# Front of a gated delta-rule attention kernel reordered: key norms first, key products shared between VectorE and GpSimd, channel-outermost query-key sums

**Profile.** How to read it: one execution, slowest core, us unless ns; L and a number is a source line. 1 busy time by engine, 2 the same in 40 slices (tenths; PEclk the granted TensorE clock), 3 DMA queues, 4 the chain that set the end, 5 groups by cost and what they waited for, 6 DMA issues and landing times.

```text
span 337.9 us, 5516 instructions
## 1 busy us (share of the span) xinstructions
PE 284.4 (84%) x1444; PEld 200.1 (59%) x1444; DVE 255.2 (76%) x709; ACT 194.7 (58%) x562; POOL 231.1 (68%) x329
## 2 busy tenths in 40 slices
PE   6899989599799479998999871269899999898883
PEld 5344535335462366556576650269899988887663
DVE  3755989999999999999999698829755655455205
ACT  1469869710733424665663699647677765655324
POOL 2535099694999999999994424576777777777600
PEclk9999999969959769997979785559999999999999
DMA  6344532420000150010114632211112111222174
GB/s 199 71 138 118 176 113 69 135 64 0 0 1 0 29 142 19 16 32 0 35 31 93 228 147 63 62 47 49 54 49 52 58 47 50 51 55 53 48 250 125
DMA packets 34695, 25.07 MB, mean 74 GB/s; under 512 B 12880, under 2 KB 32336, under 8 KB 34544
## 3 DMA queue, kind: packets, MB, share of 16 engines
q1 hardware_dynamic: 30432, 19.17, 19.4%
q0 software_dynamic: 2592, 5.38, 6.0%
q10 hardware_dynamic: 1648, 0.27, 0.6%
HBM read 15.70 MB, written 9.11 MB: 73 GB/s over the span
## 4 chain that ended last, share of the span: by engine, by line
DVE 38%; PE 14%; POOL 13%; issue 10%; DMA 3%; ACT 2%; DVEq 0%; POOLq 0%; SPq 0%; ACTq 0%
DVE banks L1204 7%; POOL expert_rows L1001 7%; PE banks L1619 7%; DVE banks L1186 7%; POOL us L993 6%; DVE outer L1195 4%; DVE ring L1172 3%; PE banks L1629 3%; PE banks L1671 2%; DVE banks L1150 1%; DVE ring L1145 1%; DVE slots_buf L1328 1%; DMA gateT<-expert_rows 1%; DVE x_all L1271 1%; DVE banks L1128 1%
## 5 line engine op out<-in xcount | busy, mean ns | idle before, releaser
L1551 PE MATMUL banks<-slots_buf,ident 128*128 128x256 f32 (+3 forms) x236 | 58.7, 396 | 8.9 <-POOL slots_buf L109 8.7
L1619 PE MATMUL banks<-states 128*128 128x128 f32 (+1 forms) x468 | 61.0, 282 | 0.0
L1551 PEld LDWEIGHTS banks<-slots_buf,ident 128*128 128x128 f32 x236 | 40.1, 206 | 28.2 <-POOL slots_buf L109 11.6
L1619 PEld LDWEIGHTS banks<-states 128*128 128x128 f32 (+1 forms) x468 | 55.9, 188 | 0.5 <-DVE slots_buf L1361 0.2
L993 POOL DMA_INDIRECT us<-expert_inputs,src x39 | 37.8, 969 | 15.3 <-issue 11.0
L1001 POOL DMA_INDIRECT expert_rows<-wx,dest x39 | 38.4, 985 | 12.9 <-issue 10.7
L1361 DVE TENSOR_TENSOR slots_buf<-slots_buf,banks 128x384 f32<-128x384 f32 x39 | 21.6, 554 | 31.0 <-ACT slots_buf L766 30.9
L1481 PE MATMUL banks<-front 128*128 128x512 f32 x96 | 42.8, 595 | 0.7 <-ACT front L547 0.7
L109 POOL TENSOR_TENSOR slots_buf<-states,qn 128x256 f32<-128x256 f32 x59 | 37.6, 680 | 1.0 <-ACT states L676 0.9
L766 ACT ACTIVATE slots_buf<-banks 128x384 f32<-128x384 f32 x39 | 19.1, 490 | 32.2 <-PE banks L1619 32.2
L1444 PE MATMUL banks<-slots_buf,ident 128*128 128x448 f32 (+1 forms) x64 | 33.9, 704 | 3.9 <-ACT rn L512 3.4
(11 more groups left out here) (258 smaller groups left out, 564.2 us busy)
## 6 DMA issues: line engine op xcount, KB each, us to landing
qkv_scratch<-qs SPq DMA_DIRECT2D x12, 256.0 KB, 2.3
raw<-qkv_scratch SPq DMA_DIRECT2D x6, 512.0 KB, 3.4
raw<-_ffn_gate_up_weight_dram SPq DMA_DIRECT2D x1, 2816.0 KB, 10.1
x_all<-in_L_attn_x_dram SPq DMA_DIRECT2D x4, 256.0 KB, 5.1
front<-n_L_ffn_down_weight_dram SPq DMA_DIRECT2D x2, 512.0 KB, 4.9
o_scratch<-qs SPq DMA_DIRECT2D x8, 128.0 KB, 1.8
slots_buf<-o_scratch SPq DMA_DIRECT2D x8, 128.0 KB, 2.5
expert_inputs<-qs SPq DMA_DIRECT2D x4, 256.0 KB, 2.3
```

The source lines that it names most:

```text
L1551: mm(output_rows(n, s), ident[:, :], slot_rows(slots, s, first_row(s)), start=(s == 0), stop=(not last_block and s == SLOTS - 1)).then_inc ...
L1619: ins = mm(banks[0:m, bank, q * P:(q + 1) * P], gu_cur[:, k, at + h0:at + h0 + m], rhs, start=True, stop=True)
```

**Timings so far.**

| | us |
|---|---|
| median of 3 runs (lowest to highest) | 339.39 (339.29 to 339.86) |
| profiled execution, own time | 339.78 |
| its span in the trace | 337.9 |

**Task.**

```python
q = silu(conv4(x @ Wq + bq)).reshape(B, S, h, d);  q = q / (norm(q) + 1e-6)
k = silu(conv4(x @ Wk + bk)).reshape(B, S, h, d);  k = k / (norm(k) + 1e-6)
v = silu(conv4(x @ Wv + bv)).reshape(B, S, h, d)
alpha, beta = sigmoid(x @ Wa + ba), sigmoid(x @ Wb + bb)
def step(St, q_t, k_t, v_t, a, b):
    Sk = einsum('bhde,bhe->bhd', St, k_t)
    St = a * St + b * einsum('bhd,bhe->bhde', v_t - a * Sk, k_t)
    return St, einsum('bhde,bhe->bhd', St, q_t)
...   # group norm, gate, Wo, residual, layernorm, then the experts
```

**Patch.**

- SP: the weights of the keys are loaded alone first (two transfers are awaited in place of four); those of queries and values follow later. The transfers of alpha and beta to HBM are issued by SP, not by ACT, and POOL reads half two's back before its last two products of half one.
- ACT: the square root of the first keys' norms comes right behind their squares, after a one-element square root; the copy that turns the keys' layout stands behind it, and silu of (1, Q) behind that. ACT adds the 1e-6 to every root, and forms the negated decays `gc_neg`.
- Half one: POOL forms 4 of the 7 groups of key products (10 of the 28 pairs) from the unscaled keys and puts beta into their decays (`dec_beta`); DVE forms the other 18 pairs, reduces in two pieces, and scales the queries after the gram. The solves of w and of u, interleaved step by step before, come one after the other.
- Half two: POOL multiplies the queries by the inverse norms; DVE only makes the reciprocals.
- The query-key products lie with the channel outermost, so that each of PE's moving operands is contiguous; before, its elements lay 8 apart.

```diff
@@ -35,6 +35,11 @@
 RING = 4
 NU = [8, CH]
 WU = 2 + (NU[0] < CH) + (NU[1] < CH)
+KK_DVE = 3
+KK_LOW = LOW[KK_DVE]
+KKS = (KK_DVE, KK_DVE + C - 1)
+GRAMS = (2, 3)
+DECAYS = (C - KK_DVE, C + 1 - KK_DVE)
 DL = D // 2
 ROUND = 1.5 * 2 ** 23
 NT = (B * S * 2 + NE * (P - 1)) // P
...
@@ -289,7 +295,7 @@
         TMP = (C - 1) * CH * D
         w_tmp, u_tmp = ring[:, 0:TMP], ring[:, TMP:2 * TMP]
         u_tmp_pool = slots_buf[:, QK + 2 * D * SH:QK + 2 * D * SH + (C - 1) * max(NU) * D]
-        qk = slots_buf[:, 0:QK].rearrange("p (m c e) -> p m c e", m=NLOW + C, c=CH)
+        qk = slots_buf[:, 0:QK].rearrange("p (e m c) -> p m c e", m=NLOW + C, c=CH)
         og = qs[:, :, :, :, :].rearrange("p a w j t -> p (a w j t)")[:, 0:S * D].rearrange(
             "p (n d t) -> p n d t", n=NB, d=D)
         sq_dump = xn[:, :, :, :].rearrange("p a j t -> p a (j t)")
...
@@ -419,10 +425,12 @@
                 h, b0 = group(g)
                 sp.dma_start(x_bh[:, b0:b0 + TG, h, :], x_v[h, :, b0:b0 + TG, :]).then_inc(x_in[g], 16)
                 if g == 0:
-                    sp.dma_start(conv_r, conv_rows.partition_broadcast(P)).then_inc(w_conv, 16)
-                    for i, w in enumerate((Wq, Wk, Wv)):
-                        sp.dma_start(w_proj[:, i, :], w).then_inc(w_conv, 16)
+                    sp.dma_start(conv_r[:, K], conv_rows[K].partition_broadcast(P)).then_inc(w_conv, 16)
+                    sp.dma_start(w_proj[:, K, :], Wk).then_inc(w_conv, 16)
                 if g == 1:
+                    for i, w in ((Q, Wq), (V, Wv)):
+                        sp.dma_start(conv_r[:, i], conv_rows[i].partition_broadcast(P)).then_inc(w_early, 16)
+                        sp.dma_start(w_proj[:, i, :], w).then_inc(w_early, 16)
                     sp.dma_start(w_proj[:, 3, :], Wg).then_inc(w_early, 16)
                     sp.dma_start(w_ab[:, 0:H], Wa).then_inc(w_early, 16)
                     sp.dma_start(w_ab[:, H:2 * H], Wb).then_inc(w_early, 16)
@@ -447,6 +455,11 @@
                     sp.wait_ge(conv_out[h, w], 2 * 16)
                     sp.dma_start(raw[:, h, w, :, :], qkv_d[h, w].rearrange("b (h d) t -> (b h) d t", h=H)
                                  ).then_inc(raw_in[h, w], 16)
+                    if w == K:
+                        sp.wait_ge(ab_sig, h + 1)
+                        for k in range(2):
+                            sp.dma_start(ab_d[h, k].rearrange("b h t -> h b t"),
+                                         ab_sb[k * H:(k + 1) * H, :, :]).then_inc(ab_out[h], 16)
             sp.wait_ge(xr_ready, T)
             for q, (h0, m) in enumerate(HC):
@@ -500,6 +513,9 @@
                 act.wait_ge(raw_in[h, w], 16)
                 nc.scalar.activation(square[:, w * D * SH:(w + 1) * D * SH],
                                      raw[:, h, w].rearrange("p d t -> p (d t)"), ACT.Square).then_inc(sq_ready, 1)
+
+            def turn(h, w):
+
                 nc.scalar.copy((kn if w == K else qn)[:, h * SH:(h + 1) * SH, :],
                                raw[:, h, w].rearrange("p d t -> p t d")).then_inc(turned, 1)
@@ -510,6 +526,8 @@
                 if h:
                     act.wait_ge(kq_ready, n - 1)
                 nc.scalar.activation(rn[:, w, :], ss[:, 1, :] if n == 0 else banks[:, 6, 0:SH], ACT.Sqrt).then_inc(root_ready, 1)
+                act.wait_ge(root_ready, 2 * n + 1)
+                nc.scalar.activation(rn[:, w, :], rn[:, w, :], ACT.Copy, bias=QK_EPS).then_inc(root_ready, 1)
             def lend_u():
@@ -526,11 +544,14 @@
             def tails(h):
-                act.wait_ge(decay_ready, h + 1)
+                act.wait_ge(decay_ready, DECAYS[h])
                 if h:
                     act.wait_ge(kd_ready, h)
                 for i in range(C - 1):
                     nc.scalar.copy(tail[:, i, :], dec[:, LOW[i] + C - 2 - i, h * CH:(h + 1) * CH]).then_inc(tail_ready, 1)
+                if h:
+                    act.wait_ge(gram_used, GRAMS[0])
+                nc.scalar.activation(gc_neg[:, :, :], gc[:, :, h * CH:(h + 1) * CH], ACT.Copy, scale=-1.0).then_inc(tail_ready, 1)
             def move_aq(h):
@@ -555,24 +576,30 @@
                 h, b0 = group(g)
                 if (g, w) == (1, AB):
                     pad(2)
+                if (g, w) == (0, Q):
+                    pad(3)
                 if (g, w) == (1, Q):
                     squares(0, K)
-                if (g, w) == (0, V):
-                    pad(3)
+                    act.wait_ge(const_ready, 4)
+                    nc.scalar.activation(gn_s[:, 7:8], all_ones[:, 0:1], ACT.Sqrt)
                     root(0, K)
+                    turn(0, K)
                 if (g, w) == (2, K):
+                    tails(0)
                     squares(0, Q)
+                    turn(0, Q)
                 if (g, w) == (3, K):
                     root(0, Q)
-                    tails(0)
-                if (g, w) == (2, Q):
+                if (g, w) == (3, AB):
                     lend_u()
                 if (g, w) == (3, Q):
                     squares(1, K)
+                    turn(1, K)
                 if (g, w) == (2, V):
                     root(1, K)
                 if (g, w) == (3, V):
                     squares(1, Q)
+                    turn(1, Q)
                 act.wait_ge(proj_psum, nth((g, w)))
                 if w == AB:
                     if g == 2:
@@ -582,10 +609,6 @@
                     if g % 2:
                         act.wait_ge(ab_moved, g + 1)
                         nc.scalar.activation(ab_sb[:, :, :], ab_sb[:, :, :], ACT.Sigmoid).then_inc(ab_sig, 1)
-                        act.wait_ge(ab_sig, h + 1)
-                        for k in range(2):
-                            act.dma_start(ab_d[h, k].rearrange("b h t -> h b t"),
-                                          ab_sb[k * H:(k + 1) * H, :, :]).then_inc(ab_out[h], 16)
                     continue
                 if h:
                     act.wait_ge(conv_out[0, w], 2 * 16)
...
@@ -882,8 +905,9 @@
             for h in range(NH):
                 c0, c1 = h * CH, (h + 1) * CH
-                pool.wait_ge(ab_out[h], 32)
-                pool.dma_start(ab_bh[:, h, :, :], ab_d[h].rearrange("k b h t -> (b h) k t")).then_inc(ab_in[h], 16)
+                if h == 0:
+                    pool.wait_ge(ab_out[0], 32)
+                    pool.dma_start(ab_bh[:, 0, :, :], ab_d[0].rearrange("k b h t -> (b h) k t")).then_inc(ab_in[0], 16)
                 pool.wait_ge(ab_in[h], 16)
                 al = ab_bh[:, h, 0, :].rearrange("p (c r) -> p r c", r=C)
@@ -898,6 +922,18 @@
                                               al[:, i + 1:i + 2, :].broadcast_to([P, n, CH]), ALU.mult))
                 gp.tensor_tensor(gc[:, 1:C, c0:c1], dec[:, 0:C - 1, c0:c1],
                                  al[:, 0:1, :].broadcast_to([P, C - 1, CH]), ALU.mult).then_inc(decay_ready, 1)
+                if h == 0:
+                    beta = ab_bh[:, 0, 1, :].rearrange("p (c r) -> p r c", r=C)
+                    pool.wait_ge(decay_ready, 1)
+                    for i in range(KK_DVE, C - 1):
+                        n = C - 1 - i
+                        gp.tensor_tensor(dec_beta[:, LOW[i] - KK_LOW:LOW[i] - KK_LOW + n, :], dec[:, LOW[i]:LOW[i] + n, c0:c1],
+                                         beta[:, i + 1:C, :], ALU.mult).then_inc(decay_ready, 1)
+                    pool.wait_ge(kq_ready, 1)
+                    for i in range(KK_DVE, C - 1):
+                        n = C - 1 - i
+                        gp.tensor_tensor(kk[:, LOW[i]:LOW[i] + n], k4[:, i + 1:C, c0:c1],
+                                         k4[:, i:i + 1, c0:c1].broadcast_to([P, n, CH, D]), ALU.mult).then_inc(kk_pool, 1)
                 if h and NU[0]:
                     solve_u(0)
@@ -905,8 +941,13 @@
                 gp.tensor_tensor(us[:, h * SH:(h + 1) * SH, :].rearrange("p t d -> p d t"), raw[:, h, 2],
                                  ab_bh[:, h, 1:2, :].broadcast_to([P, D, SH]), ALU.mult).then_inc(v_scaled, 1)
-                pool.wait_ge(kq_ready, 2 * (h + 1))
-                if h:
+                if h == 0:
+                    pool.wait_ge(kq_ready, 2)
+                else:
+                    pool.wait_ge(q_inverse, 1)
+                    pool.wait_ge(turned, 4)
+                    own.link(gp.tensor_tensor(qn[:, SH:S, :], qn[:, SH:S, :], rn[:, Q, :].unsqueeze(2).broadcast_to([P, SH, D]), ALU.mult))
+                    pool.wait_ge(kq_ready, 3)
                     pool.wait_ge(qk_psum, h)
                 for i in range(C - 1):
                     n = C - 1 - i
@@ -914,9 +955,13 @@
                                      k4[:, i:i + 1, c0:c1].broadcast_to([P, n, CH, D]), ALU.mult).then_inc(qk_ready, 1)
                 gp.tensor_tensor(qk[:, NLOW:NLOW + C], q4[:, :, c0:c1], k4[:, :, c0:c1], ALU.mult).then_inc(qk_ready, 1)
-                pool.wait_ge(tail_ready, (C - 1) * (h + 1))
+                if h == 0:
+                    pool.wait_ge(ab_out[1], 32)
```

(122 more changed lines are left out.)

**Predicted.** DVE was taken to set the pace up to a fixed-rate scan, with GpSimd following. 2.7 us gained less 1.6 of waiting gave about 1.1, taken as 1.4: 339.4 - 1.4 = 338.0 us, range 335.0 to 340.4.

**After the run.** Run time went up by 1.1%.

| | before | after |
|---|---|---|
| median us (lowest to highest), 4 runs each | 339.62 (339.29 to 339.98) | 343.73 (342.14 to 345.08) |
| profiled execution, own time | 339.78 | 343.54 |
| its span | 337.9 | 341.7 |

The ratio is 1.0113, with an interval of 1.0084 to 1.0143: the change made the kernel about 1.1% slower. Its four times spread over 2.9 us where those of the kernel before spread over 0.7; but 25 later executions of the kernel before spread over 2.9 us too (338.82 to 341.69), so a wider spread is not shown.

What follows compares the result with a forecast made beforehand.

Steps and rivals of the forecast that it cites:

- 2.7 us off DVE in half two: Half two before the scan: DVE loses two additions (0.26 us each), the query multiply (1.22) and gc_neg (0.93).
- half one even: Half one: DVE loses 1.5 us of key products and a 1.65 us wait, against 2.4 us lost by separate solves.
- 1.6 us of waiting for the copy of w: Half two: silu of (1, Q) is delayed on ScalarE, w comes at about 67 to 68, DVE waits some 1.6 us.
- a small allowance: On the sum of about 1.1 us: somewhat more if ScalarE's delay is smaller than traced; 1.4 us was subtracted.
- GpSimd would follow: Half two: GpSimd starts its products at about 84 instead of 85.15, a gain near 1.1 us that its slack tops up.
- the scan runs at a fixed rate to its end: Scan, from about 91.8 us: its rate is fixed, so the time falls by what its start gains, if GpSimd follows.
- The squares of half one's queries: Front: silu's delay pushes the queries' HBM trip, their sum of squares on TensorE and half two's convolutions by 2 to 4 us.
- The rival named as strongest: Front: full silu delay, w 4.5 us late, GpSimd's queue full, scan 1.5 us later: 340.9 us; slower overall given 0.21.

**Why the prediction was wrong.**

The forecast was 338.0 us and faster; measured were 343.73 against 339.62 us.

The front up to the scan's start was sized nearly right. The sum was 2.7 us off DVE in half two, half one even, and 1.6 us of waiting for the copy of w: 1.1 us, stated with a small allowance as 1.4. In the trace half two is 2.65 us shorter, DVE waits 2.00 us for w, half one ends 0.7 us earlier, and the scan starts 1.37 us earlier (90.43 instead of 91.80). That it met the 1.4 to the tenth is partly luck: the last two errors cancel. That GpSimd would follow was right as well: it starts half two's query-key products 3.3 us earlier (81.87 instead of 85.15), not 1.1, since TensorE's sums over the contiguous layout take 9.64 us instead of 16.97 and no longer hold it up.

The step that failed is the sentence that the scan runs at a fixed rate to its end, so that the time falls by what its start gains as long as GpSimd follows. For the scan behind its first two products the rate held (84.1 and 84.6 us), but those two took 2.8 us more, and the way behind the scan 2.0 us more. One cause is shown; two more, both of TensorE's clock, are in part argued; none of them is in the sum:

- **The main cause: the scan's first two outer products met two long instructions of GpSimd.** They are the scan's only products with both inputs in SBUF, and each has to wait for a GpSimd instruction beside it to end. Before, they fell among instructions of about 1 us (0.98 and 1.11) and took 2.41 us together; after, GpSimd is 4.0 us further (its product of 1024 elements starts at 90.47, not at 94.50), the scan only 1.4, so that they meet two products of 1024 elements (2.35 and 2.26 us) and take 5.17 us. With their u in PSUM, and nothing else altered, they take 0.75 us and the ratio falls from 1.0113 to 1.0009, about 3.5 us, while the same edit in the kernel before leaves the time as it was (0.9998); with GpSimd's two instructions cut into eight each they take 1.79 us. The price is not fixed: in other profiled executions with the same products in SBUF, where the scan started 0.2 us earlier or 2.7 us later, they took 3.48 and 3.54 us. The Trainium skill, SBUF — State Buffer, section "Who interferes with whom", says that a VectorE instruction with two SBUF inputs contends with a GpSimd instruction that reads SBUF, that this is an exclusive lock, and that the order of issue decides who blocks. The trace agrees in both directions, with the second product, which began 0.27 us behind GpSimd's and ended 0.39 us after it, and with a GpSimd product that took 2.74 instead of 2.35 us when it came second. The first product, recorded 0.04 us ahead of GpSimd's long one and yet served after it, shows that starts so close together don't tell who wins.
- **TensorE's new idle time in the front.** The squares of half one's queries come 4.2 us later (39.52 instead of 35.30; the prediction had 2 to 4), and TensorE waits 3.03 us for them. The prediction priced the delay but not the clock: in two of the four profiles with this wait (scan start 90.43, 90.22, 93.15 and 92.17) TensorE's clock fell to half, once 0.9 us before and once 1.2 us after the end of the wait, the sums of squares took 3.79 and 2.76 instead of 2.05 us, and the scan started 2.9 and 2.0 us later than at 90.22. The profiled execution of the changed kernel itself was not one of them. With six idle matmuls in the wait the ratio fell from 1.0009 to 0.9946 on top of u in PSUM, and from 1.0113 to 1.0031 alone. The clock as the reason is argued from this: the profiled executions of these two kernels gained only 0.2 us in the front over those of the kernels without the six matmuls, which had full clock there too, and in the second the products in SBUF also fell better (3.48 us). The Trainium skill, TensorE: Matmul & The Clock Gate, section "What's actually happening", says that the gate follows how busy TensorE has been recently, and that its rhythm does not start afresh with the kernel; the levels 1.00 and 0.50 (2.4 and 1.2 GHz) after the same wait agree.
- **TensorE's idle time in the tail.** GpSimd ran ahead of the scan, waited 2.83 and 2.62 us for its results, and TensorE with it; the last block ran mostly at 0.50, and the way from the scan's last reduce to the group norm took 10.2 instead of 8.6 us. With TensorE kept busy there it took 8.7, and the ratio fell from 1.0113 to 1.0060. This too differs from one execution to the next: with u in PSUM and the same wait of 2.1 to 2.2 us the way took 8.7 us in one profile and 9.5 in another.

The terms are not additive to the tenth, as the start times and the clock move each other. With u in PSUM and the six matmuls the same change is 0.5% faster than the kernel before (338.01 against 340.02 us, ratio 0.9946), close to the 0.4% that the forecast claimed; with the u in PSUM on both sides, and no more, it gains nothing (1.0009 against 0.9998). How much the edit of the outer products would have brought without the change stays open: in the kernel before it moved the scan's end by 1.5 us in the trace, and the time not measurably (0.9998, 0.9974 to 1.0021); the six matmuls were not tried in it, as it has no such wait.

The rival named as strongest, that the copy of w comes 4.5 us late and the scan 1.5 us later, didn't happen in the profiled execution (the copy came 1.9 us later), but it is what the two profiles with half clock in the front look like: there the copy came at 68.54 and 69.53, 3.6 and 4.6 us late, and the scan started 0.4 and 1.4 us later than before the change. Even so it names neither of the two things that the changed kernel's profile shows.

**What to carry to other kernels.**

When a change shifts two engines against each other, list the VectorE instructions with two SBUF inputs on the critical path, and see which GpSimd instruction will be running beside each; one operand moved to PSUM takes the meeting away. A wait that a reordering puts on TensorE may cost more than its length even where TensorE has slack: ask which clock it may come back with, and look at more than one profile, since here two of four showed half clock.

**What the runs showed of the hardware.**

- Matmuls whose moving elements lie 8 apart cost nearly double here: the sums of half one's query-key products (32 matmuls in the trace) took 16.97 us strided and 9.64 us contiguous, both begun at half clock and ended at full clock, and 8.06 us contiguous in the one profile that had full clock throughout. GpSimd writing that layout with a wide stride took no longer (8.65 to 8.68 us against 8.67).
- A GpSimd product of 128 elements took 0.45 us, in a row they started 0.41 us apart, and one of 1024 elements took 2.35 us.
- A VectorE product with two SBUF inputs that started at 90.21 us, while a GpSimd product ran until 90.52, got in ahead of GpSimd's next and took 0.79 us; in another execution it started at 90.43 beside the same GpSimd product, came behind the next, and took 2.86 us.
- An idle stretch of 3.02 to 3.03 us of TensorE was followed by full clock in two profiles of the same instructions and by half clock, at once or 1.2 us later, in two others.
